# Causal attention with a new timetable: small TensorE products in other beats, first units' projections at the unit's end, maxima chains in three beats

**Trace summary.** One profiled execution on the slowest core, in us unless ns is written; L12 is line 12 of the kernel. 1 busy time (PEld: TensorE's weight loads), 2 busy tenths in 40 slices (PEclk: granted clock), 3 DMA queues, 4 the chain that ended last, 5 costly groups with the idle time before them and its releaser, 6 DMA issues. The chain is left out here.

```text
span 2571.5 us, 42696 instructions
## 1 busy us (share of the span) xinstructions
PE 2328.3 (91%) x14763; PEld 1285.7 (50%) x14763; DVE 1836.2 (71%) x5284; ACT 1464.4 (57%) x3272; POOL 639.5 (25%) x559
## 2 busy tenths in 40 slices
PE   5899999999999999999895999999999987999994
PEld 2345444444444444445442566666666654555552
DVE  4878777887878878877763567676667863477676
ACT  2365666666666666666573466666664223565552
POOL 4101212211212112131022122221212135345613
PEclk8899999999999999999997999999999998999997
DMA  7543444425344353434213000000000003333324
GB/s 131 104 76 56 99 78 79 80 52 108 76 76 83 61 109 68 67 74 70 44 35 107 25 17 9 17 9 17 9 17 9 1 11 101 91 84 89 92 55 90
DMA packets 138565, 159.17 MB, mean 62 GB/s; under 512 B 23218, under 2 KB 108637, under 8 KB 138256
## 3 DMA queue, kind: packets, MB, share of 16 engines
q1 hardware_dynamic: 128560, 140.09, 27.2%
q0 software_dynamic: 9216, 14.78, 3.0%
q10 hardware_dynamic: 576, 1.57, 0.2%
HBM read 105.18 MB, written 61.74 MB: 65 GB/s over the span
## 5 line engine op out<-in xcount | busy, mean ns | idle before, releaser
L569 ACT ACTIVATE pf<-psT 128x512 f32<-128x512 f32 (+3 forms) x1536 | 672.4, 497 | 390.2 <-PE psT L891 297.2
L660 DVE CUSTOM_DVE_ANT_0 psS<-psS,mask_qk 128x128 f32<-128x128 f32 (+3 forms) x1024 | 495.4, 500 | 208.6 <-PE psS L879 205.7
L879 PE MATMUL psS<-ks,qs 96*128 96x512 bf16 (+3 forms) x1536 | 504.5, 332 | 33.8 <-DVE m L660 15.6
L888 PE MATMUL psT<-qs,ks 99*128 99x512 bf16 (+3 forms) x1536 | 491.8, 328 | 9.6 <-ACT pf L569 8.1
L663 DVE TENSOR_REDUCE m<-psS 128x1 f32<-128x512 f32 x512 | 350.3, 684 | 48.2 <-PE psS L879 45.5
L860 PE MATMUL psO<-pf,vx 128*32 128x512 f32 (+3 forms) x3072 | 292.9, 499 | 0.0
L879 PEld LDWEIGHTS psS<-ks,qs 96*128 96x128 bf16 x1536 | 150.1, 98 | 266.1 <-issue 93.9
L1428 POOL TENSOR_TENSOR l_pn<-l_pr,l_rs 128x1024 f32<-128x1024 f32 x64 | 121.3, 1896 | 549.3 <-DVE l_rs L1657 549.2
L891 PE MATMUL psT<-mask_kq,ident_b 128*128 128x128 bf16 x1024 | 223.6, 220 | 0.0
L888 PEld LDWEIGHTS psT<-qs,ks 99*128 99x128 bf16 x1536 | 150.7, 98 | 115.6 <-ACT pf L569 68.6
L1395 POOL DMA_INDIRECT chosen_scratch<-h_xb,rowT x128 | 128.5, 1004 | 120.2 <-DVE h_xb L1833 74.6
(11 more groups left out here) (281 smaller groups left out, 4080.6 us busy)
## 6 DMA issues: line engine op xcount, KB each, us to landing
qs<-part_scratch SPq DMA_DIRECT2D x192, 128.0 KB, 6.2
ks<-part_scratch SPq DMA_DIRECT2D x192, 128.0 KB, 6.7
part_scratch<-qp SPq DMA_DIRECT2D x32, 384.0 KB, 2.6
part_scratch<-kp SPq DMA_DIRECT2D x32, 384.0 KB, 3.4
xin<-in_L_attn_x_dram SPq DMA_DIRECT2D x8, 1024.0 KB, 12.5
xres<-in_L_attn_x_dram SPq DMA_DIRECT2D x8, 1024.0 KB, 15.3
x_scratch<-xn SPq DMA_DIRECT2D x32, 256.0 KB, 2.1
l_xu<-x_scratch SPq DMA_DIRECT2D x16, 512.0 KB, 3.9
```

The costliest lines, as they stand in the source:

```text
L569: act.activation(pf[:, m % RING, h, 0:w], psT[:, n % 3, 0:w], ACT.Exp, scale=SCALE).then_inc(ex, 1)
L660: v.tensor_tensor_reduce(out=psS[:, ns % 3, 0:w], in0=psS[:, ns % 3, 0:w], in1=mask_qk[:, 512 - w:512], scale=1.0, scalar=-3e38, op0=ALU.a ...
L879: pe.matmul(psS[:, ns % 3, 0:w], qs[g1][0:QK_ROWS, i, P * j:P * j + P], ks[g1][0:QK_ROWS, i, a:a + w], start=True, stop=True).then_inc(sc, 1)
L888: last = pe.matmul(psT[:, n % 3, 0:w], ks[hg][:, i, P * j:P * j + P], qs[hg][:, i, a:a + w], start=True, stop=not diag)
```

**Old kernel.**

- time, median of 3 runs: 2582.24 us (2580.3 to 2582.35)
- profiled execution, its own time: 2573.22 us
- its span in the trace: 2571.5 us
- PE (TensorE) busy: 2328.3 us, 91%
- DVE (VectorE) busy: 1836.2 us, 71%
- ACT (ScalarE) busy: 1464.4 us, 57%
- POOL (GpSimd) busy: 639.5 us, 25%

**Computes.**

```python
# attention block, x: (8, 1024, 256), float32, 16 heads of 16
xn = (x - mu) / sqrt(var + 1e-6) * ln_g + ln_b
q, k, v = split(xn @ w_qkv.T + b_qkv)
scores = einsum('bhqd,bhkd->bhqk', q, k) / sqrt(16)
scores = where(causal, scores, -inf)
probs = softmax(scores / 0.1) * clip(sigmoid(xn @ w_ent.T + b_ent), 0.1, 2.0)   # gate by key
x1 = layernorm(x + 0.1 * (einsum('bhqk,bhkd->bhqd', probs, v) @ w_out.T + b_out))
# feed-forward part on x1
s_q, i_q = route(x1, q_token, 256); s_kv, i_kv = route(x1, kv_token, 512)   # 50 iterations, top k
y = local_attn(x1)                       # windows of 128, 8 heads of 64
y[i_q] += heavy_attn(x1[i_q], x1[i_kv], s_kv) * s_q
return layernorm(x1 + y)
```

**Change tried.** The slot tables of the causal part are written anew. `xt`, `at`, `y` and `v` begin earlier; two of the four `at` products move from the batch's epilogue into its second unit, and their semaphore counts follow (`at_no`). In units with `hg` 0 the projections move from beats 23 to 39 to beats 65 to 87, so their parts go out at beats 78 and 95 and both halves of the stacks are read at the unit's end; with `hg` 1 the first half is still read at beat 48. `SHIFT` is 28 instead of 32. The five steps of a maxima chain take three beats (`CHAIN`) instead of five. In the opening step, the load of batch 1 is issued behind the first stacks.

```diff
--- before.py
+++ after.py
@@ -211,18 +211,19 @@
         CHUNK_ENDS = (3, NCH - 1)
         ITEMS = NQD * NCH
 
-        SHIFT = 32
-        M1_SLOT = 37
-        XT_SLOT = (9, 12, 15, 18)
-        PJ_SLOT = {0: (23, 28, 33, 39), 1: (9, 15, 20, 26)}
-        AT_SLOT = (48, 51, 55, 58)
-        Y_SLOT = (66, 71, 76, 81)
-        V_SLOT = (40, 44, 49, 55, 65, 71, 76, 81)
-        GATE_SLOT, VX0_SLOT, VX1_SLOT = 58, 66, 10
-        OT_SLOT = {0: {45: 3, 61: 0, 89: 1, 92: 2}, 1: {32: 3, 58: 0, 61: 1, 84: 2}}
-        M0_SLOT = {0: 87, 1: 87}
-        M0_CHAIN, M1_CHAIN = BEATS // 2 + 1 + SHIFT, SHIFT
-        PARTS_OUT = {0: (35, 45), 1: (22, 33)}
+        SHIFT = 28
+        M1_SLOT = 33
+        XT_SLOT = (6, 15, 19, 23)
+        PJ_SLOT = {0: (65, 70, 79, 87), 1: (6, 15, 20, 25)}
+        AT_SLOT = {0: {2: 2, 27: 3}, 1: {2: 0, 88: 1}}
+        Y_SLOT = (37, 46, 51, 56)
+        V_SLOT = (29, 37, 41, 46, 55, 64, 69, 78)
+        GATE_SLOT, VX0_SLOT, VX1_SLOT = 49, 53, 10
+        OT_SLOT = {0: {10: 3, 42: 0, 61: 1, 75: 2}, 1: {11: 3, 51: 0, 60: 1, 74: 2}}
+        M0_SLOT = {0: 83, 1: 83}
+        M0_CHAIN, M1_CHAIN = BEATS // 2 + 1 + SHIFT, SHIFT + 1
+        CHAIN = {0: (0,), 1: (1, 2), 2: (3, 4)}
+        PARTS_OUT = {0: (78, 95), 1: (23, 36)}
         STAT_SLOT, NORM_SLOT = 62, 78
         TWO_PART = ("v", "pj", "y")
 
@@ -240,7 +241,7 @@
 
             u = 2 * b + hg
             if kind == "at":
-                return at_out, 4 * (b - 1) + k + 1
+                return at_out, at_no(b, hg, k)
             if kind == "v":
                 return v_sum, 8 * (b + 1) + k + 1
             if kind == "xt":
@@ -255,6 +256,10 @@
                 return o_out, chunk_no(u, k) + 1
             return y_sum, 4 * (b - 1) + k + 1
 
+        def at_no(b, hg, k):
+
+            return 4 * (b if hg else b - 1) + k + 1
+
         def chunk_no(u, k):
 
             return 4 * u + k if k < 3 else 4 * (u - 1) + 3
@@ -267,8 +272,9 @@
                 out[M1_SLOT] = ("m1", 0)
             out.update({s: ("ot", k) for s, k in OT_SLOT[hg].items() if f["tail" if k == 3 else "main"]})
             if f["epi"]:
-                out.update({s: ("at", k) for k, s in enumerate(AT_SLOT)})
                 out.update({s: ("y", k) for k, s in enumerate(Y_SLOT)})
+            if f["main"] if hg else f["epi"]:
+                out.update({s: ("at", k) for s, k in AT_SLOT[hg].items()})
             if f["vals"]:
                 out.update({s: ("v", k) for k, s in enumerate(V_SLOT)})
             if f["ahead"]:
@@ -377,7 +383,7 @@
                     sp.dma_start(qs[g][QK_ROWS:QK_ROWS + PARTS, 4 * half:4 * half + 4, :],
                                  stat_dram[half].rearrange("(c h t) k -> c h (t k)", c=PARTS, h=4)).then_inc(m_in, 16)
 
-                if hg == 0 and (mid or 0 <= b + 2 < B):
+                if hg == 0 and (mid or 0 <= b < B - 2):
 
                     need(sp, xn_ready, NT * (b + 2))
                     sp.dma_start(xin[:], x[b + 2].rearrange("(t p) n -> p t n", p=P)).then_inc(x_in, 16)
@@ -389,7 +395,7 @@
                         maxima(u, 1)
                     if f["proj"] and n in PARTS_OUT[hg]:
                         parts_out(PARTS_OUT[hg].index(n))
-                    if f["proj"] and n == BEATS // 2:
+                    if f["proj"] and hg == 1 and n == BEATS // 2:
                         stacks(0)
                     if f["ahead"] and n == M0_SLOT[hg] + 1:
                         maxima(u + 1, 0)
@@ -399,9 +405,13 @@
                         sp.dma_start(x1_dram[b - 1][2 * P * k:2 * P * k + 2 * P, :].rearrange("(t p) n -> p t n", p=P),
                                      xn[:, 2 * k:2 * k + 2, :]).then_inc(x1_out, 16)
                 if f["proj"]:
-                    if not mid and (b, hg) == (-1, 0):
-                        need(sp, stk[0][0], 192)
+                    if hg == 0:
+                        stacks(0)
                     stacks(1)
+                if (b, hg) == (-1, 0):
+                    sp.wait_ge(stk[0][0], 192)
+                    need(sp, xn_ready, NT)
+                    sp.dma_start(xin[:], x[1].rearrange("(t p) n -> p t n", p=P)).then_inc(x_in, 16)
 
             every_step(sp, step)
             sp.wait_ge(x1_out, 16 * 4 * B)
@@ -438,7 +448,7 @@
                 f = flags(b, hg, mid)
                 u = 2 * b + hg
                 for n in range(BEATS):
-                    if not mid and (b, hg, n) == (-1, 0, 46):
+                    if not mid and (b, hg, n) == (-1, 0, 94):
                         need(pool, pj_lo, 4)
                         for g in range(2):
                             need(pool, k_ones, g)
@@ -544,10 +554,10 @@
                         need(act, pj_rest, 4 * (u + 2) + k + 1)
                         act.activation((kp if isk else qp)[:, 1, 512 * half:512 * half + 512], rest[:, k % 2, :],
                                        ACT.Copy).then_inc(pj_mid, 1)
-                    if f["epi"] and n - 1 in AT_SLOT:
-                        k = AT_SLOT.index(n - 1)
+                    if (f["main"] if hg else f["epi"]) and n - 1 in AT_SLOT[hg]:
+                        k = AT_SLOT[hg][n - 1]
                         kt, half = divmod(k, 2)
-                        need(act, at_ps, 4 * (b - 1) + k + 1)
+                        need(act, at_ps, at_no(b, hg, k))
                         act.activation(AOT[:, kt, 512 * half:512 * half + 512], bank_of("at", b, hg, k), ACT.Copy).then_inc(at_out, 1)
                     if f["epi"] and n - 11 in Y_SLOT:
 
@@ -665,12 +675,14 @@
                         chunk_sums(OT_SLOT[hg][n - 1])
                     if n - 2 in OT_SLOT[hg] and f["tail" if OT_SLOT[hg][n - 2] == 3 else "main"]:
                         chunk_out(OT_SLOT[hg][n - 2])
-                    if f["main"] and 0 <= n - M1_CHAIN <= 4:
-                        maxima(u, 1, n - M1_CHAIN)
+                    if f["main"] and n - M1_CHAIN in CHAIN:
+                        for stage in CHAIN[n - M1_CHAIN]:
+                            maxima(u, 1, stage)
                     if f["main"] and n == M1_SLOT + 1:
                         maxima_out(u, 1)
-                    if f["ahead"] and 0 <= n - M0_CHAIN <= 4:
-                        maxima(u + 1, 0, n - M0_CHAIN)
+                    if f["ahead"] and n - M0_CHAIN in CHAIN:
+                        for stage in CHAIN[n - M0_CHAIN]:
+                            maxima(u + 1, 0, stage)
                     if f["ahead"] and n == M0_SLOT[hg] + 1:
                         maxima_out(u + 1, 0)
                     if f["norm"] and 0 <= n - STAT_SLOT < NT:
@@ -806,8 +818,8 @@
                         src, done = (AO, at_ps) if kind == "at" else (xn, xt_ready)
                         if kind == "xt":
                             need(pe, xn_ready, NT * (b + 1) + 4 * half + 4)
-                        elif k == 0:
-                            need(pe, o_out, 4 * u)
+                        else:
+                            need(pe, o_out, 4 * (2 * b if hg else 2 * b - 1) + 3 + half)
                         for t in range(4):
                             last = pe.transpose(to[:, P * t:P * t + P], src[:, 4 * half + t, P * kt:P * kt + P], ident[:])
                     elif kind == "ot":
```

**Outcome.** The edit cost 1.0% of the run time.

The kernel after the change takes 2609.13 us (2602.39 to 2613.22, four runs) against 2581.69 us before: a ratio of 1.0104, 95% interval 1.0082 to 1.0127. The forecast was 37 us less; it came out 27 us more. The profiled execution took 2607.65 us.

What follows compares the result with a forecast made beforehand. TensorE was taken to set the pace. In ten units 38 us saved less 15 us given back left 2.3 us a unit, 37 us in sixteen; opening and end about cancel: 2546 us, range 2524 to 2572.

Steps and rivals of the forecast that it cites:

- small products in the one bank `psM`: TensorE's waits at psM, about 48 of 64 us idle in ten units; at least four beats between products would save 38 us.
- the change leaves the work and only moves it: Causal part: same work, small products at least four beats apart, maxima two or four beats behind their chain; no size given.
- 10 of its 16.5 us were to go: TensorE's wait for transposed maxima, behind the chain's last VectorE step: some 10 of 16.5 us expected to go in ten units.
- the give-back: 15 us of 38 lost again in ten units: TensorE meets VectorE more often, two output chunks closely follow their ScalarE copy.
- The danger that was named: Stack loads at the unit's end: first half lands after 26 us, TensorE stands 8 us in seven batches; about 2600 us.

**Why the prediction was wrong.**

The main cause of the slower time is that the maxima chain of each batch's first unit (`hg` 0) now meets GpSimd's bias addition. In that chain VectorE turns the row maxima into bf16 parts, which TensorE then transposes. The chain's cast on VectorE stands until the addition of 4.5 us ends (up to 4.46 us instead of 0.18), TensorE waits 1.3 to 4.4 us for it in each of seven units, and then runs for some microseconds at 1.2 GHz. Holding the addition back until the chain was done took the kernel from 2609.13 to 2569.28 us. Of these 40 us, 22.6 are the wait for the maxima itself (23.8 us in the causal part before that edit, 1.2 after it). The rest goes with the clock: in the trace its lower level lasts 44 us between 105 and 1,370 us with the collision, and 3 us without, which at half speed is up to 20 us, an estimate.

The Trainium skill has this rule: its page "SBUF — State Buffer", section "Who interferes with whom", says that VectorE and GpSimd share one pair of ports, that a cast which runs in a two-port mode takes the pair as an exclusive lock, and that whichever issues second is blocked for the whole instruction of the other. The trace agrees: the cast ended with the addition, and with the addition in eight pieces it stood 0.60 us, about one piece. That page of the Trainium skill also says that a VectorE instruction with at most one SBUF input, outside those modes, does not contend with GpSimd. The trace agrees here as well: with the old timetable and the addition put on its chain, the masked maximum on a PSUM bank took 0.70 us in the middle of the addition, as always.

Point by point:

- That the small products in the one bank `psM` (transposes, projections, output chunks) would stop waiting for each other was right. In ten units these waits fell from 48 to about 13 us once the addition was out of the way; the forecast was 38 us less, the trace has 35.
- The step that failed first is the claim that the change leaves the work and only moves it, at no price but for the score banks (`psS` and `psT`, which VectorE and ScalarE empty) and the ScalarE copies in front of two output chunks. The maxima chain was moved four beats earlier, and the forecast looked at what waits for the chain (10 of its 16.5 us were to go; 16.4 us stayed), not at what GpSimd runs at beats 29 to 31. That term was missing: 40 us.
- The second is the size of the give-back. The forecast took 15 us back in ten units, for TensorE meeting VectorE more often at the score banks and for those copies. With the addition out of the way the waits for score banks that the profile shows went from 15.7 to 39.3 us, 24 more, most of it on ScalarE (4.2 to 22.6 us) and not on VectorE; the copies cost 1 us. Ten units then take 818.0 us, the same as the 817.9 before, though TensorE idles 12 us less.
- Those 12 us are found when the starts of the products are counted, which the trace records (their ends, and so the busy time, are modelled). Take each product's time to the next start, less about the shortest that its kind shows in the kernel before and in the one with the addition held back: an estimate of what TensorE lost. It is 234 us in ten units in both kernels. In front of the small products it fell from 70 to 36 us, and in front of the score products it rose from 36 to 71. So the whole gain was lost again in front of the score products, 35 us where 15 us was taken for it; 24 of them show as waits for the score banks, and the rest falls inside modelled product lengths, where it counts as busy.
- Putting `junk`, ScalarE's summing for the routing, four beats later took 16 us off the wait for ScalarE and left the time as it was (2568.81 us): 7 us moved to waits for VectorE, and the lower clock level lasted 24 us instead of 3. What would make the units shorter stays open.
- Without the collision the change is worth 11.5 us by the medians (2569.28 against 2580.79, ratio 0.9961, interval 0.9945 to 0.9976), not 37. The profiled executions do not place these 11.5 us: they lie only 4.5 us apart, none of it in the ten units.
- The danger that was named, stacks landing too late for the second unit's scores, did not come, so that the 2600 us put on it lie near the measured time is chance. The loads took a little longer to land (7.9 us by the median, 6.2 before), and TensorE waited for one once, 1.2 us, in the opening 92 us, where the kernel before waits 1.1 us too.
- That the timetable's slots by themselves cost the time is excluded from both sides: the new table without the collision is not slower, and the old table with the addition put on its chain took 2597.80 us, 18 us more than without.

**What to carry to other kernels.**

Before a short VectorE instruction on a critical chain is moved, see in the timeline what GpSimd runs at its new place: beside a long GpSimd instruction in SBUF a cast of 0.2 us can take all of that instruction's length. Such a stand counts as busy time, not as a wait, so it shows as one line's maximum far above its median. Remedies cost little: one semaphore that holds the GpSimd instruction back was worth 40 us here, cutting it into eight 33 us. And before a wait is removed, ask which wait stands behind it: here, by that estimate, 34 us taken from the small products were all lost again in front of the score products.

**What the hardware showed beyond that.**

A wait of TensorE cost nearly twice its own length here. In seven units the collision made it wait 1.3 to 4.4 us each, and when 22.6 us of this wait were gone the time fell by 40 us: after a wait of 4.43 us products of 512 columns took 0.63 us instead of 0.38, and the granted clock was 0.60 over the next 6 us.

In the old timetable, steps of the chain that ran beside GpSimd's shorter subtractions (1.15 us each) were stretched as well: a 128x32 subtraction on VectorE took 0.73 us instead of 0.19, and ended when GpSimd's did (606.54 and 606.49 us). So the collision isn't confined to casts, nor to the one long addition.
